# Top-2 experts computed on 15 sorted blocks of tokens instead of densely, and one set of statistics for two norms, in a two-layer decoder

## What was changed

The expert stage sorts the (token, expert) pairs of a sequence by expert into blocks of 128 rows, at most 2 x 4 + 8 - 1 = 15 blocks, each for one expert. VectorE and TensorE work out ranks, slots and the expert of each block; GpSimd scatters the tokens to DRAM with 8 indirect DMAs; SyncE reads them back sorted, and for each block reads the expert's number into a register and loads its 512 KB of weights from DRAM into one of four buffers of the lane. The results go back to DRAM, and 8 indirect DMAs gather them. Only the shared network stays dense. At the end of a Mamba layer, the layer norm and the norm inside the cross attention are made from one set of statistics. D u is added to the sum of states by TensorE (ScalarE scales u in place). The SyncE stream is interleaved by a table too, and all TURNS are new. Counts for the other engines and names are left out here.

```diff
+NBK = 2 * NT + E - 1
+BUFS = 4
...
+        sorted_x = [nc.dram_tensor(f"sorted_x_{i}", (NBK * P, D), F32, kind="Internal").ap() for i in (0, 1)]
+        sorted_y = [nc.dram_tensor(f"sorted_y_{i}", (NBK * P, D), F32, kind="Internal").ap() for i in (0, 1)]
...
+            m.weights = [we[:, BUFS * i + j, :] for j in range(BUFS)]
...
+        def two_norms_vector(t, dst, inner, src):
...
+            t.eng.tensor_scalar(t.m.rstd2[:, :], t.m.mv[:, :, 1], 1.0 + EPS, EPS * EPS, ALU.mult, ALU.add)\
+                .then_inc(t.s["stats_ready"], 1)
+            t.eng.tensor_scalar(t.m.rstd[:, :], t.m.mv[:, :, 1], EPS, None, ALU.add).then_inc(t.s["stats_ready"], 1)
+            for to, by in ((inner, t.m.rstd2), (dst, t.m.rstd)):
...
         def mamba_tensor(t):
...
+                if n == 8:
+                    for c in range(NB):
+                        yield
+                        t.w(t.s["skip_ready"])
+                        pe.matmul(sum_banks[c], ident, t.m.u[:, c, :], start=False, stop=False)
...
         def mamba_vector(t):
...
-                bank = t.a.banks[c]
-                dve.scalar_tensor_tensor(t.m.yg[:, c, :], t.m.u[:, c, :], W("mamba", "d_skip")[:, c:c + 1], bank,
-                                         ALU.mult, ALU.add).then_inc(t.s["sums_read"], 1)
-            yield
-            t.w(t.s["sums_read"], 2)
-            dve.tensor_tensor(t.m.yg[:, :, :], t.m.yg[:, :, :], t.m.zs[:, :, :], ALU.mult).then_inc(t.s["gated_ready"], 1)
+                dve.tensor_tensor(t.m.yg[:, c, :], t.a.banks[c], t.m.zs[:, c, :], ALU.mult).then_inc(t.s["gated_ready"], 1)
             yield
             yield from residual_vector(t, t.m.y_flat, 2.0)
-            yield from norm_vector(t, t.m.x, t.m.y, "norm_ready")
+            yield from two_norms_vector(t, t.m.x, t.m.inner, t.m.y)
...
         def cross_vector(t, inner):
...
-            if inner:
-                yield from norm_vector(t, t.m.y, t.m.x, "norm_ready")
...
         def experts_tensor(t):
...
+            yield from turn_group(0)
+            for b in range(NBK + 1):
+                if b < NBK:
+                    if b % 4 == 1 and 4 * (b // 4 + 1) < NBK:
+                        yield from turn_group(b // 4 + 1)
+                    yield
+                    t.w(t.s[f"weights{b % BUFS}_loaded"], 16)
+                    pe.wait_ge(t.s["a_freed"], turned[b // 4])
+                    bank = t.a.open()
                     for f in range(NF):
...
+                        ins = pe.matmul(tok(bank, f), t.m.weights[b % BUFS][:, f * P:(f + 1) * P], tok(t.m.xsT, b),
+                                        start=(f == 0), stop=(f == NF - 1), skip_group_check=True)
                     ins.then_inc(t.s["a_filled"], 1)
...
+                if b >= 1:
+                    k = b - 1
...
+                    bank = t.ps["v"][k % 2]
+                    for f in range(NF):
+                        ins = pe.matmul(bank[:, 0:D], t.m.hid[:, k % 2, f, :],
+                                        t.m.weights[k % BUFS][:, FF + f * P:FF + (f + 1) * P],
+                                        start=(f == 0), stop=(f == NF - 1))
+                    ins.then_inc(t.s["block_filled"], 1)
...
         def experts_vector(t):
...
+            for b in range(NBK):
+                yield
+                dve.wait_ge(t.s["block_filled"], NBK * t.row + b + 1)
+                dve.tensor_copy(t.m.xs[:, b, :], t.ps["v"][b % 2][:, 0:D]).then_inc(t.s["block_copied"], 1)
...
         def experts_pool(t):
...
+            t.w(t.s["slots_ready"])
...
+            for n in (0, 1):
+                for i in range(NT):
+                    k = NT * n + i
+                    t.eng.indirect_dma_start(t.m.sorted_x, bass.IndirectOffsetOnAxis(ap=t.m.slots[:, k:k + 1], axis=0),
+                                             t.m.x[:, i, :], None).then_inc(t.s["scattered"], 16)
...
+                if n == 0:
+                    t.w(t.s["sorted_stored"], 16 * 4)
+                for i in range(NT):
+                    k = NT * n + i
+                    t.eng.indirect_dma_start(t.m.ys[:, n, i, :], None, t.m.sorted_y,
+                                             bass.IndirectOffsetOnAxis(ap=t.m.slots[:, k:k + 1], axis=0))\
+                        .then_inc(t.s[f"gathered{n}"], 16)
...
+        def row_sync(t):
...
+            def load(k):
+                e = sp.value_load(m.of_block[0:1, k:k + 1], min_val=1, max_val=E)
+                sp.dma_start(m.weights[k % BUFS], experts_in[bass.DynSlice(e, 1)].rearrange("e p z -> p (e z)"))\
+                    .then_inc(t.s[f"weights{k % BUFS}_loaded"], 16)
+
+            yield
+            t.w(t.s["blocks_known"])
+            for k in range(BUFS):
+                load(k)
+            yield
+            t.w(t.s["scattered"], 16 * 2 * NT)
+            for n, (a, z) in enumerate(((0, 4), (4, NBK))):
+                sp.dma_start(m.xs[:, a:z, :], blocked(m.sorted_x[a * P:z * P, :])).then_inc(t.s[f"sorted{n}_loaded"], 16)
+            for k in range(BUFS, NBK):
+                yield
+                sp.wait_ge(t.s["block_copied"], NBK * t.row + k - BUFS + 1)
+                load(k)
```

More of the change, by code:

```diff
@@ L403, in decoder_kernel @@
         shared_names = ("start_loaded cross_loaded loaded cb_loaded zeros_ready a_ready w_in_ready gate_ready "
-                        "setup_filled setup_freed setup_done stored0 stored1 stored2 stored3 "
-                        + " ".join(f"expert{k}_loaded" for k in range(E + 1)))
+                        "setup_filled setup_freed setup_done stored0 stored1 stored2 stored3 shared_loaded zeroed ")
         shared = {n: sem(n) for n in shared_names.split()}
@@ L493, in setup_vector @@
             dve.wait_ge(t.s["cross_loaded"], 16)
+            dve.wait_ge(t.s["cb_loaded"], 16)
+            dve.tensor_scalar(rank_w[:, :], cbv["band3"][:, P:2 * P], -1.0, 1.0 / P, ALU.is_lt, ALU.mult)
+            for h in range(2):
+                dve.tensor_scalar(block_iota[:, E * h:E * h + E], W("const", "iota"), float(E * h), None, ALU.add)
             rope = W("rope5", "tables", f=4, t=NT)
@@ L569, in norm_vector, with two_norms_pool @@
             t.w(t.s[done])
+        def two_norms_vector(t, dst, inner, src):
+            for i in range(NT):
+                ins = t.eng.bn_stats(t.m.rowstat[:, i, :], src[:, i, :])
+            yield from t.w.step(ins)
+            for i in range(NT):
+                ins = t.eng.bn_aggr(t.m.mv[:, i, :], t.m.rowstat[:, i, :])
+            yield from t.w.step(ins)
+            t.eng.tensor_scalar(t.m.rstd2[:, :], t.m.mv[:, :, 1], 1.0 + EPS, EPS * EPS, ALU.mult, ALU.add)\
[3 more added lines that the diff above has]
+                yield
+                t.w(t.s["rstd_ready"])
+                for i in range(NT):
+                    ins = t.eng.tensor_scalar(to[:, i, :], src[:, i, :], t.m.mv[:, i, 0:1], by[:, i:i + 1],
+                                              ALU.subtract, ALU.mult)
+                ins.then_inc(t.s["norm_ready"], 1)
+        def two_norms_pool(t):
+            for v in (t.m.rstd2, t.m.rstd):
+                yield
+                t.w(t.s["stats_ready"])
+                inverse_root(t, v[:, :], "rstd_ready")
         def inverse_root(t, v, done):
@@ L848, in mamba_pool @@
                     .then_inc(t.s["state_ready"], 1)
-            yield from norm_pool(t)
+            yield from two_norms_pool(t)
             t.v.use(1)
@@ L859, in cross_tensor @@
                 pe.wait_ge(t.s["setup_done"], 1)
-            t.w(t.s["norm_ready"], 2 if inner else 1)
-            turn_tensor(t, t.m.y if inner else t.m.x)
+            t.w(t.s["norm_ready"])
+            turn_tensor(t, t.m.inner if inner else t.m.x)
+            if inner:
+                t.w.count(t.s["norm_ready"], 1)
             yield
@@ L943, in cross_vector @@
             yield
+            if inner:
+                t.w(t.s["norm_ready"], 2)
             yield from residual_vector(t, t.m.y_flat)
@@ new lines, in experts_tensor @@
+            for f in range(NF):
+                yield
+                if f == 0 and t.row == 0:
+                    t.w(t.s["shared_loaded"], 16)
+                pe.matmul(t.a.open(), shared_w[:, f * P:(f + 1) * P], t.m.xT[:, :], start=True, stop=True)\
+                    .then_inc(t.s["a_filled"], 1)
+            hid_at = t.a.at
+            yield
+            t.w(t.s["hot_ready"])
+            if t.row == 0:
+                pe.wait_ge(t.s["setup_done"], 1)
+            bank = t.v.open()
@@ new lines, in experts_tensor @@
+            hot = t.m.eqt[:, :, :]
+            pe.matmul(bank[:, 0:NT * E], rank_w[:, :], hot, start=True, stop=False, skip_group_check=True)
+            for i in range(NT):
+                ins = pe.matmul(bank[:, (i + 1) * E:(NT + 1) * E], mean_w, hot[:, i:i + 1, :].to_broadcast([P, NT - i, E]),
+                                start=False, stop=(i == NT - 1), skip_group_check=True)
+            ins.then_inc(t.s["v_filled"], 1)
+            yield
```

(257 more changed lines are left out.)

112 lines of the change are left out of this document (44 added, 68 removed), and 108 rows, old and new, of the table TURNS.

## The computation

```python
x = _layernorm(x + _L0_attn_ref(x, ...))       # Mamba: y = scan(u, delta, A, B, C) + u * D; y * silu(z); out_proj; + x
x = _layernorm(x + _L0_xattn_ref(x, ctx, ...)) # its first step is another _layernorm(x), with gamma and beta
x = _layernorm(x + _L0_ffn_ref(x, ...))

def _ffn(x, w1, b1, w2, b2):
    return gelu(x @ w1.T + b1) @ w2.T + b2     # 128 -> 512 -> 128

def _L0_ffn_ref(x, ...):
    routing = softmax(xf @ router_w.T + router_b)          # 8 experts
    sel_w, sel_idx = top_k(routing, 2)
    sel_w = sel_w / sel_w.sum(-1, keepdims=True)
    comb = zeros_like(routing).at[arange(U)[:, None], sel_idx].set(sel_w)
    acc = sum over the 8 experts of comb[:, e, None] * _ffn(xf, expert e)
    return _ffn(xf, shared) + acc
```

## Where the time went without the edit

| | before |
|---|---|
| median of 3 runs | 1603.57 us |
| profiled execution: time / span | 1595.33 us / 1593.5 us |
| PE busy | 1339.7 us (84%) |
| VectorE busy | 1048.9 us (66%) |
| ScalarE busy | 821.2 us (52%) |
| GpSimd busy | 332.0 us (21%) |
| mean granted TensorE clock | 0.93 |

### Its profile

One profiled execution on the slowest core, in us unless ns is written; L12 is line 12 of the kernel. 1 busy time (PEld: TensorE's weight loads), 2 busy tenths in 40 slices (PEclk: granted clock), 3 DMA queues, 4 the chain that ended last, 5 costly groups with the idle time before them and its releaser, 6 DMA issues. The chain is left out here.

```text
span 1593.5 us, 23002 instructions
## 1 busy us (share of the span) xinstructions
PE 1339.7 (84%) x8604; PEld 843.1 (53%) x8604; DVE 1048.9 (66%) x2151; ACT 821.2 (52%) x2046; POOL 332.0 (21%) x184
## 2 busy tenths in 40 slices
PE   6677769999999788889775866899989987978986
PEld 5222346676666456456531323577756654654673
DVE  5799973115887778367459998621268877845764
ACT  2555424433765456556626552444357735765664
POOL 0146632000000331032011664310000024202210
PEclk9789889999999979979987898899999998999898
DMA  6500000000000010001000000000000000000000
GB/s 252 211 0 1 0 1 27 1 1 1 2 1 1 27 27 15 1 14 28 1 27 0 0 1 0 14 14 1 1 1 2 1 1 14 21 8 14 15 14 14
DMA packets 12928, 30.90 MB, mean 19 GB/s; under 512 B 1425, under 2 KB 5905, under 8 KB 12562
## 3 DMA queue, kind: packets, MB, share of 16 engines
q1 hardware_dynamic: 8978, 23.14, 3.9%
q10 hardware_dynamic: 3840, 6.29, 1.7%
HBM read 17.89 MB, written 5.24 MB: 15 GB/s over the span
## 5 line engine op out<-in xcount | busy, mean ns | idle before, releaser
L847 POOL TENSOR_TENSOR scratch<-scratch 128x1024 f32<-128x1024 f32 x64 | 149.8, 2353 | 143.7 <-DVE scratch L813 121.6
L1026 ACT ACTIVATE scratch<-psum,w_experts 128x512 f32<-128x512 f32 x144 | 98.7, 687 | 147.3 <-PE psum L982 143.3
L573 POOL TENSOR_TENSOR rstd<-rstd,w_const 128x4 f32<-128x4 f32 x32 | 33.3, 1042 | 636.5 <-DVE rstd L561 635.8
L665 PE MATMUL psum<-scratch,w_const 128*128 128x512 f32 x256 | 142.6, 685 | 25.9 <-POOL scratch L847 25.9
L573 POOL TENSOR_TENSOR small<-small,w_const 128x16 f32<-128x16 f32 x32 | 98.5, 3081 | 309.7 <-DVE small L1558 309.7
L813 DVE TENSOR_TENSOR_SCAN scratch<-psum,scratch 128x512 f32<-128x512 f32 x128 | 149.7, 1207 | 8.9 <-ACT psum L738 8.4
L1006 PEld LDWEIGHTS psum<-expert_weights,scratch 128*128 128x128 f32 x1152 | 134.0, 192 | 17.8 <-issue 17.3
L1070 DVE SCALAR_TENSOR_TENSOR y<-psum,comb,y 128x128 f32<-128x128 f32 x128 | 36.0, 344 | 160.3 <-PE psum L1006 160.3
L982 PE MATMUL psum<-xT,expert_weights 128*128 128x512 f32 x288 | 133.5, 596 | 3.3 <-ACT scratch L1026 3.3
L1006 PE MATMUL psum<-expert_weights,scratch 128*128 128x128 f32 x1152 | 135.2, 275 | 0.9 <-DVE y L1070 0.9
L1511 ACT ACTIVATE scratch<-psum,mx 128x128 f32<-128x128 f32 x256 | 90.1, 376 | 72.9 <-DVE mx L1599 72.7
(11 more groups left out here) (226 smaller groups left out, 2937.8 us busy)
## 6 DMA issues: line engine op xcount, KB each, us to landing
scratch<-scratch ACTq DMA_DIRECT2D x48, 128.0 KB, 2.3
expert_weights<-in_expert_weights SPq DMA_DIRECT2D x9, 512.0 KB, 9.0
folded_products<-expert_weights SPq DMA_DIRECT2D x8, 512.0 KB, 2.6
folded<-folded_products SPq DMA_DIRECT2D x8, 512.0 KB, 3.3
w_local<-in_local SPq DMA_DIRECT2D x1, 3122.0 KB
scratch<-in_cross SPq DMA_DIRECT2D x1, 2624.5 KB, 12.9
x<-in_x SPq DMA_DIRECT2D x4, 256.0 KB, 3.0
out<-xT SPq DMA_DIRECT2D x4, 256.0 KB, 2.4
```

The costliest lines, as they stand in the source:

```text
L573: t.eng.tensor_tensor(v, v, W("const", "neg_half").to_broadcast([P, v.shape[1]]), ALU.pow).then_inc(t.s[done], 1)
L665: ins = pe.matmul(sum_banks[c], ident, t.m.hC[:, 2 * ((n - 1) % 2) + c, :], start=(n == 1), stop=(n == NS))
L847: t.eng.tensor_tensor(t.m.hC[:, 2 * (n % 2):2 * (n % 2) + 2, :], t.m.hs[:, n % 2], C, ALU.mult)\
L1026: act.activation(t.m.hid[:, k % 2, f, :], t.a.take(), ACT.Gelu_apprx_tanh, bias=W("experts", "b1")[:, c:c + 1]).then_inc(t.s["a_freed"], 1)
```

## Forecast, written ahead of the run

TensorE sets the expert stage's pace until something else takes over; afterwards, per pair, 15 + 10 + 62 (loads) + 10, about 97 to 110 us in place of 134, near 60 us gained in all: 1548 us, range 1490 to 1635.

## On the chip

The kernel now needs 3.6% less time.

| | before | after |
|---|---|---|
| median (4 runs each) | 1603.99 us | 1544.04 us |
| ratio, 95% interval | | 0.9643, 0.9597 to 0.9689 |
| profiled execution: time / span | 1595.33 / 1593.5 us | 1545.9 / 1544.1 us |
| PE busy | 1339.7 us | 1269.2 us |
| GpSimd busy | 332.0 us | 395.7 us |

The changed kernel is 60 us faster. Busy time per engine, as in the earlier trace rows, now in three stretches of the first half of the kernel: routing and the shared network, the blocks, and what follows them.

The account below looks back on a forecast made before the run.

Parts of the forecast that it names:

- forecast of some 60 us: Whole kernel: 97 to 110 us per pair in place of 134, a gain of 24 to 37 per pair, near 60 in all.
- The Mamba side: End of the Mamba layer: the merged norm saves some 4 us of latency per pair, one 1.04 us power among it.
- The blocks: Expert blocks: thirty loads, 15.7 MB per pair at 252 GB/s, take 62 us against 56 us of block products.
- The way there: Before the first block: scatter and reading back, mostly hidden by the shared network, leave about 10 us per pair open.
- the prediction's prices: TensorE products in the expert stage: 0.235 us per 128-column product, 0.92 us per 512-column one; 134 us per pair before.
- The end of the stage: After the last block: storing and gathering leave about 10 us per pair open.
- A ceiling of 112 us: Expert stage: TensorE products fall from 134 to 78 us per pair, saving at most 56 per pair, 112 in all.
- The feared way to the other side: Block loads do not stream: thirty at 4.4 us take 132 us, 172 per pair, about 1680 us; slower 0.23.

## Looking back

### Why the forecast of some 60 us held, and which of its terms did not

**The cause.** The kernel is faster because the expert stage needs fewer TensorE products, and TensorE set the pace of that stage: in the kernel before it was busy for all 50 of 50 us there, at a granted clock of 1.00. The stretch from the router to the window stage's value products fell from 150 us per pair of lanes to 123 and 127. That is 51 us in all, where the two traces differ by 49. That work taken off TensorE there shortens the kernel is shown without any sorting: with four of eight networks left out of the dense kernel, 119 us of products by their durations, 100 us came off the end when the middle four were left out and 86 us when the last four were.

**The Mamba side.** One set of statistics for two norms was to save 4 us of latency per pair of lanes. Put into the kernel before by itself, together with D u on TensorE, it left the time at 0.9998 (0.9972 to 1.0024): nothing, and a saving of 8 us is excluded. VectorE lost 5.2 and 2.5 us of work in the two Mamba stretches, TensorE and ScalarE took on 2.5 to 3.9 and 2.2 to 2.4 us, and the relief did not reach the end. In the changed kernel, too, the second pair of sequences takes 195.6 us from its first Mamba product to its first router product, as before. This step of the prediction was wrong. Whether the new order tables contribute by themselves was not tried; the gain is that of the sorting with its tables.

**The blocks.** The prediction set the block stretch to 62 us, by the rate of the loads at 252 GB/s, against 56 us of products. It took 67.6 and 69.2 us. With only the first four loads of each sequence it took 59.9 and 59.5 us and the kernel 20 us less. So TensorE nearly fills the stretch by itself (57.8 us busy), and the loads add 8 to 10 us on top: that term was too small by 6 to 7 us per pair.

The reason given for that term was off as well: the trace shows late loads rather than a full rate. The 30 loads of the first pair moved their 15.7 MB between 262.8 and 344.1 us, at 193 GB/s, with at most four in flight at once, while all DMA traffic of the core reached 382 GB/s in one 3.5 us slice of that time. TensorE's waits for weights, 5.3 and 5.4 us per pair, fall almost all where one lane runs alone: by the semaphores, the first seven blocks in its stream are the first lane's and the last eight the second lane's, and there only that lane's four buffers serve. The kernel issues a buffer's next load only when its block is copied. The first such load was issued at 285.7 us and landed at 289.4, and the product that waited for it began at 289.5. The 15 blocks in between, with the lanes mixed, waited for weights 0.3 us in both pairs together. That is read from the trace; no run had more buffers or another mix of lanes.

**The way there**, scattering the tokens and reading them back sorted, was to leave 10 us open beside 15 us of the shared network. From the first router product to the first block product the changed kernel takes 29.6 us in the first half and 32.0 us in the second. Some 7 us of that are routing that the kernel before has as well (its stretch to the last expert product is 141 us, with products of 134 by the prediction's prices), so 23 and 25 us stand against the 25. The size came out, but not for the reason given: with every step through DRAM left out the stretch takes 29.6 and 33.2 us, so scatter and reading back cost about nothing there. TensorE is busy 27.3 of the 30 us from 250 to 280 us, with routing, ranks and the shared network, and the first block product starts 1.2 us after the shared network's last one ends. The 8 scatters take 1.26 us each, 0.96 us busy and 0.30 us between two, where the prediction took 1 us, but that work covers them.

**The end of the stage** is the step whose reason was wrong. The prediction put 10 us per pair on storing and gathering. From the last block product to the last value product of the window stage the changed kernel takes 26 us per pair where the kernel before took 10. But without store and gather it still takes 24 and 23 us, so these account for 2 to 3 of the 16 us more; the kernel is only 13 us faster in all (the intervals overlap, so the size is loose). The dense kernel without its last four networks, which gathers nothing, has 25 us there too. What makes the stretch long is the opening of the window stage, a chain of short hand-overs. Dense products of the other lane used to lie beside it. With the middle four networks left out of the dense kernel, these last products stay, and the stretch is 9.9 us again. In the changed kernel the table of turns puts this opening, and the first lane's sum and norm ahead of it, behind the second lane's last blocks: with every step through DRAM left out, VectorE begins the first lane's sum 8.7 us after that lane's last block is copied, though nothing else holds it back. Whether another table would cover the chain was not tried. In the open chain TensorE also runs at half clock:

```profile
340.00:348.00 8.00, 6.25 (x49) 5.49 (x48) 3.31 (x15) 3.42 (x12) 0.00 (x0) 1.00 0.62 196
348.00:356.00 8.00, 2.73 (x12) 2.20 (x12) 3.19 (x26) 0.60 (x1) 5.41 (x6) 0.73 0.19 52
356.00:364.00 8.00, 5.96 (x13) 2.85 (x13) 4.69 (x21) 1.19 (x2) 3.37 (x4) 0.50 0.16 39
```

(changed kernel; the columns are the stretch and its length, busy time of TensorE, its weight loads, VectorE, ScalarE and GpSimd, the granted clock, and the DMA's share and rate). TensorE is busy 2.73 of 8 us, the granted clock falls from 1.00 to 0.50, that is from 2.4 to 1.2 GHz, and the pairs of 512-column instructions that follow take 2.07 us; in the kernel before, at 1.00, they took 1.12. The Trainium skill, "TensorE: Matmul & The Clock Gate", Part 1, says that the gate passes clock pulses by how busy the array has lately been; the trace agrees, with the 2.73 us ahead of the 0.50.

**The sum.** A ceiling of 112 us, 57 us gained by the ratio. With every step through DRAM left out 28 us more come off. That leaves 27 us; the opening of the window stage is 13 us per pair longer in that run than before, 26 us. That these two numbers meet is partly luck. When the cover was tested in the dense kernel it gave back some 14 us, and the 19 us that were still missing there no run took apart. And in the four kernels that sort the first router product comes at 249.3 to 250.5 us, in the kernel before at 243.4: some 6 to 7 us lost ahead of the expert stage, whose cause is open.

In the prediction's own terms a pair of lanes took 107 and 110 us: 23 and 25 up to the blocks, 68 and 69 for the blocks, and 16 for what the end grew by. The terms add up to 97 us, because the blocks were set 6 to 7 us and the end 6 us too small; that would have been a gain of 74 us. The forecast was near the measured 60 us because it widened the 97 to 110 us without a term for it, and in this part it was luck. What held is that TensorE's products set the pace and that about half of the ceiling would be lost.

**The feared way to the other side**, loads that do not stream and take 4.4 us each one after the other, did not come. A load took 5.1 us to land, but up to four were in flight at once, so thirty took 81 us and not 132, and all but 8 to 10 us of that lay beside TensorE's work.

### What to carry to other kernels

Before taking work off a pacing engine, look at what that work covers: the last products of one lane hid the next stage's chain of hand-overs in the other lane, and about half of the ceiling's loss was not in the new steps through DRAM. Where a static table orders the lanes, look also for work that is ready and stands behind another lane's. Where dense work can be left out, test its worth by leaving it out at two places, in the middle and at the end of its stage, before building the sorting. And a saving on an engine that does not set the end, such as the second norm's statistics, is worth trying alone: here, together with the sum moved to TensorE, it was worth nothing.

### What the runs showed of the hardware

- An indirect DMA of 128 rows of 512 bytes keeps GpSimd busy 0.96 us (median), and the next one starts 0.30 us later. From issue to landing the gathers took 3.1 us and the scatters 4.6 us at the median, while weights were loading. By the fit for one DMA in the Trainium skill, "DMA: Bandwidth & Descriptors", Anatomy of one DMA, 2.0 us and the bytes at 436 GB/s, a DMA of 64 KB would take an estimated 2.15 us; the gathers' measured 3.1 us count here.
- In the changed kernel, 512 KB loads of the tile `folded` landed after 3.3 and 3.4 us at 527 and 532 us, away from the blocks, and after 4.9 to 6.5 us among the loads of the block stretches. The weight loads themselves took 5.1 us at the median, with at most four of them in flight, while all DMA traffic ran at 268 GB/s in the 68 us of the first blocks.
- The granted clock stayed at 0.50 for 17 us in the window stage's opening, in both halves of the changed kernel. In the kernel before it was 1.00 from 226 us on, through the whole expert stage and beyond.
